# Two y products and three low parts of h move from VectorE to GpSimd in a fused attention and feed-forward layer

## What was changed

The y products of groups 0 and 1 leave VectorE's order and enter GpSimd's, each in two halves of 128x256. The low parts (0,2), (1,2) and (2,2) of h leave VectorE's order and enter GpSimd's; only (3,2) stays on VectorE. The rest of the order of each engine is as it was.

```diff
--- before.py
+++ after.py
@@ -49,7 +49,7 @@
 F_BANKS = [(6, 7)] * (NG - 1) + [(2, 5)]
 
 
-H_LO_POOL = [(g, jp) for g in range(NG) for jp in range(JP) if jp < JP - 1]
+H_LO_POOL = [(g, jp) for g in range(NG) for jp in range(JP) if (g, jp) != (NG - 1, JP - 1)]
 H_LO_DVE = [(g, jp) for g in range(NG) for jp in range(JP) if (g, jp) not in H_LO_POOL]
 
 
@@ -817,14 +817,6 @@
                 nc.vector.scalar_tensor_tensor(num[:, g % 2], halves(TQ_BANK), 1.0, cum_kv[:, g], ALU.add,
                                                ALU.mult).then_inc(num_ready, 1)
 
-            def y_product(g):
-
-                wait(dve, num_ready, g + 1)
-                wait(dve, rec_ready, KC * (g + 1))
-                wait(dve, y_hi, g - 1)
-                wait(dve, y_lo, g - 1)
-                nc.vector.tensor_mul(y[:, g % 2], num[:, g % 2], rec[:, g % 2]).then_inc(y_ready, 1)
-
             def p_product(g):
 
                 wait(dve, u_filled, g + 1)
@@ -936,14 +928,12 @@
             reciprocal_w(0, 1)
             numerator(0)
             kv_tiles(1)
-            y_product(0)
             scan_w(1)
             reciprocal_w(1, 0)
             scan_kv(1)
             reciprocal_w(1, 1)
             numerator(1)
             kv_tiles(2)
-            y_product(1)
             p_product(0)
             scan_w(2)
             scan_kv(2)
@@ -975,12 +965,10 @@
             h_product(1, 0)
             h_product(1, 1)
             p_product(3)
-            h_lo_part(0, 2)
             h_product(1, 2)
             residual2(0)
             statistics2(0)
             residual1(3)
-            h_lo_part(1, 2)
             statistics1(3)
             x1T_lo_part(2)
             variance1(3)
@@ -994,7 +982,6 @@
             statistics2(1)
             h_product(3, 1)
             variance2(1)
-            h_lo_part(2, 2)
             h_product(3, 2)
             h_lo_part(3, 2)
             residual2(2)
@@ -1142,12 +1129,14 @@
             load_int_weights('gate', gate_w, w_gate_t)
             rx_rows(2)
             load_int_weights('up', up_w, w_up_t)
+            y_product(0)
             rqk_tiles(2, 0, TT)
             y_lo_part(0)
             load_int_weights('down', down_w, w_down_t)
             rx_power(2)
             xT_lo_part(3)
             wo_lo_part()
+            y_product(1)
             y_lo_part(1)
             rqk_tiles(3, 0, TT)
             p_lo_part(0)
@@ -1165,15 +1154,18 @@
             minus_mean_rstd1(2)
             h_lo_part(0, 0)
             h_lo_part(0, 1)
+            h_lo_part(0, 2)
             h_lo_part(1, 0)
             p_lo_part(3)
             h_lo_part(1, 1)
             rstd1_rows(3)
             minus_mean_rstd1(3)
+            h_lo_part(1, 2)
             h_lo_part(2, 0)
             rstd2_rows(0)
             minus_mean_rstd2(0)
             h_lo_part(2, 1)
+            h_lo_part(2, 2)
             h_lo_part(3, 0)
             rstd2_rows(1)
             minus_mean_rstd2(1)
```

## The computation

```python
def _L0_attn_ref(x, w_qkv, w_swiglu, w_out):
    qkv = jnp.einsum('btd,ed->bte', rms_norm(x), w_qkv)
    q, k, v = jnp.split(qkv, 3, axis=-1)
    q = rms_norm(q)
    k = rms_norm(k)
    w = jnp.exp(k)
    kv = w * v
    w = jnp.cumsum(w, axis=1)
    kv = jnp.cumsum(kv, axis=1)
    y = kv / (w + 1e-06)
    y = jax.nn.sigmoid(q) * y
    uv = jnp.einsum('bte,fe->btf', y, w_swiglu)
    u, g = jnp.split(uv, 2, axis=-1)
    return x + jnp.einsum('btd,ed->bte', u * jax.nn.silu(g), w_out)
...
def _L0_ffn_ref(x, w_gate, w_up, w_down):     # weights: int32 * (1/127)
    gate = jnp.einsum('bsd,hd->bsh', x, wg)
    up = jnp.einsum('bsd,hd->bsh', x, wu)
    h = jax.nn.silu(gate) * up
    return jnp.einsum('bsh,dh->bsd', h, wd)
x = L0_attn_x
x = _layernorm(x + _L0_attn_ref(x, L0_attn_w_qkv, L0_attn_w_swiglu, L0_attn_w_out), axis=-1)
x = _layernorm(x + _L0_ffn_ref(x, L0_ffn_w_gate, L0_ffn_w_up, L0_ffn_w_down), axis=-1)
```

## Baseline

| | before |
|---|---|
| time, median of 3 runs | 93.24 us (93.19 to 93.89) |
| the profiled execution's own time | 93.0 us |
| its span, slowest core | 91.2 us (cores 89.8 to 91.2) |
| TensorE busy | 78.3 us, 86% |
| VectorE busy | 66.0 us, 72%, 115 instructions |
| ScalarE busy | 54.1 us, 59% |
| GpSimd busy | 53.9 us, 59%, 89 instructions |
| chain that ended last | TensorE 46%, GpSimd 12%, VectorE 10%, issue 9%, ScalarE 8%, DMA 8% of the span |

### One profiled run, no edit

One profiled execution on the slowest core, in us unless ns is written; L12 is line 12 of the kernel. 1 busy time (PEld: TensorE's weight loads), 2 busy tenths in 40 slices (PEclk: granted clock), 3 DMA queues, 4 the chain that ended last, 5 costly groups with the idle time before them and its releaser, 6 DMA issues.

```text
span 91.2 us, 1756 instructions; the slowest of 8 cores (89.8 to 91.2 us)
## 1 busy us (share of the span) xinstructions
PE 78.3 (86%) x608; PEld 59.4 (65%) x608; DVE 66.0 (72%) x115; ACT 54.1 (59%) x129; POOL 53.9 (59%) x89
## 2 busy tenths in 40 slices
PE   4917968699999999797799999999999999999800
PEld 1202334485688466576688798888898899889600
DVE  1028086799999999999979999429394367857770
ACT  5101763999979869943562675748520965795140
POOL 6303279689699829447826237696804218699650
PEclk9999589999999999999999999999999999999998
DMA  1879899100789940000000000000000000003306
GB/s 35 44 279 263 247 384 310 48 0 0 115 93 143 113 65 4 0 4 7 0 0 0 0 0 7 0 0 0 0 0 7 0 0 0 0 0 121 116 13 217
DMA packets 5736, 6.01 MB, mean 66 GB/s; under 512 B 352, under 2 KB 5216, under 8 KB 5728
## 3 DMA queue, kind: packets, MB, share of 16 engines
q1 hardware_dynamic: 4400, 4.72, 18.1%
q0 software_dynamic: 1328, 1.18, 10.2%
HBM read 6.03 MB, written 1.05 MB: 78 GB/s over the span
## 4 chain that ended last, share of the span: by engine, by line
PE 46%; POOL 12%; DVE 10%; issue 9%; ACT 8%; DMA 8%; SPq 2%; POOLq 1%; DVEq 0%; ACTq 0%
PE ps L443 11%; PE ps L440 11%; PE ps L457 9%; DMA qkv_st<-w_qkv_t 8%; PE ps L336 4%; POOL rqk L1056 4%; PE ps L377 3%; ACT junk_x L586 3%; POOL y_l L1076 3%; DVE cum_kv L798 2%; PE ps L372 2%; DVE rec L810 2%; PE ps L371 2%; POOL argqk L1053 2%; DVE num L817 1%
## 5 line engine op out<-in xcount | busy, mean ns | idle before, releaser
L810 DVE RECIPROCAL rec<-cum_w 128x256 f32<-128x256 f32 x8 | 13.9, 1733 | 0.0
L1085 POOL TENSOR_TENSOR h_l<-h,h_h 128x512 f16<-128x512 f32 x8 | 9.6, 1216 | 4.6 <-ACT h_h L641 4.6
L870 DVE SCALAR_TENSOR_TENSOR h<-ps,sil_gate 128x512 f32<-128x512 f32 x12 | 8.2, 684 | 5.6 <-PE ps L443 5.6
L634 ACT ACTIVATE sil_gate<-ps 128x512 f32<-128x512 f32 x12 | 7.2, 596 | 7.0 <-PE ps L443 6.8
L443 PE MATMUL ps<-x1T_l,gate_w 128*128 128x256 f16 x48 | 9.2, 273 | 0.0
L443 PE MATMUL ps<-x1T_l,up_w 128*128 128x256 f16 x48 | 9.2, 273 | 0.0
L440 PE MATMUL ps<-x1T_h,gate_w 128*128 128x256 f16 x48 | 9.2, 273 | 0.0
L440 PE MATMUL ps<-x1T_h,up_w 128*128 128x256 f16 x48 | 9.2, 273 | 0.0
L371 PE MATMUL ps<-y_h,swi_hi 128*128 128x256 f16 x32 | 7.6, 273 | 0.6 <-ACT y_h L615 0.6
L372 PE MATMUL ps<-y_h,swi_lo 128*128 128x256 f16 x32 | 7.6, 273 | 0.0
L457 PE MATMUL ps<-down_w,h_l 128*128 128x256 f16 x48 | 7.5, 273 | 0.0
(11 more groups left out here) (119 smaller groups left out, 229.1 us busy)
## 6 DMA issues: line engine op xcount, KB each, us to landing
x_in<-x SPq DMA_DIRECT2D x4, 256.0 KB, 8.2
qkv_st<-w_qkv_t SPq DMA_DIRECT2D x3, 256.0 KB, 5.3
xT_in<-x_t SPq DMA_DIRECT2D x3, 256.0 KB, 8.8
out<-o_sb SPq DMA_DIRECT2D x3, 256.0 KB, 2.2
swi_st<-w_swiglu_t SPq DMA_DIRECT2D x1, 512.0 KB, 9.1
gate_w<-w_gate_t POOLq DMA_DIRECT2D x1, 384.0 KB, 5.0
up_w<-w_up_t POOLq DMA_DIRECT2D x1, 384.0 KB, 7.3
down_w<-w_down_t POOLq DMA_DIRECT2D x1, 384.0 KB, 6.2
```

The source lines that it names most:

```text
L810: nc.vector.reciprocal(rec[:, g % 2, c, :], cum_w[:, g, c, :]).then_inc(rec_ready, 1)
L870: nc.vector.scalar_tensor_tensor(h[:, g % 2, jp], halves(GU_BANKS[k][1]), DEQ, sil_gate[:, g % 2, jp], ALU.mult, ALU.mult).then_inc(h_read ...
L1085: nc.gpsimd.tensor_sub(h_l[:, g % 2, 2 * jp:2 * jp + 2, :], h[:, g % 2, jp], h_h[:, g % 2, 2 * jp:2 * jp + 2, :]).then_inc(h_lo_pool, 1)
```

## On the chip

Run time went up by 4.6%.

The change makes the kernel slower: 97.94 us median (97.2 to 99.25) against 93.32 us for the kernel before beside it. The ratio is 1.0456, with a 95% interval of 1.0376 to 1.0536, or about 4.3 us; it compares fast executions alone, and so leaves out the 99.25, which is over 1.5% above the fastest execution of this kernel. The profiled execution took 97.86 us, and its slowest core, core 7, has a span of 96.1 us (all cores 92.1 to 96.1).

The account below looks back on a forecast made before the run. The prediction took TensorE to bound the kernel where the change acts last, almost without a gap from 58 us on. It summed 93.24 + 2.6 (new wait) - 0.2 (front half) = 95.6 us, range 94.4 to 96.6.

Parts of the forecast that it names:

- The direction: Whole kernel: slower by over 1% at chance 0.86; within 1% 0.10, faster by over 1% 0.04.
- the main step: TensorE at the low half of h(1,2): GpSimd delivers it at 71.75, wanted at 69.13, a new wait of about 2.6 us.
- What follows hangs on TensorE's order and moves by the same amount: Behind TensorE's wait for h(1,2): all later work shifts by the wait's length, about 2.6 us.
- The wait's own price: TensorE's fixed order at the low part of h(1,2): the late part adds 2.6 us to the time.
- The front half: VectorE gains up to 1.36 us, TensorE and ScalarE get GpSimd's rows 0.6 to 0.9 later; net gain 0.2 us.
- The low parts (0,2) and (2,2) at nothing: These parts of h, moved to GpSimd, land ahead of their use, so they were given no effect.
- The sum: Whole kernel: 93.24 + 2.6 for the wait - 0.2 for the front half = 95.6 us.

## Review

### Why the prediction was wrong

**The direction and the main step held.** The prediction said that the low part of h(1,2), placed behind the statistics of group 3 in GpSimd's order, would land late, at 71.75 us, and leave TensorE waiting about 2.6 us. With this part moved alone it landed at 70.68 + 1.15 = 71.83 us on a core that started like the one before, and the wait is 2.57 us on all eight cores of the changed kernel. It is the main cause: with this one part moved alone, the kernel took 98.06 against 93.83 us (ratio 1.0436), and with the whole change but this part ahead of the statistics it took 93.11 us (ratio 0.9938). GpSimd's load plays no role.

**The step that failed: "What follows hangs on TensorE's order and moves by the same amount".** The work behind the wait did not only move, on some cores it ran slower, and the sum had no term for that. On three of eight cores the granted clock fell from 1.00 to 0.50 (2.4 to 1.2 GHz) behind the wait, for about 3 us; there, pairs of products started 0.43 us apart instead of 0.22. From VectorE's first scan to its first mv2 row, five cores took 59.7 us and these three 61.1 to 61.4, so it costs such a core 61.23 - 59.66 = 1.6 us (1.4 to 1.7 on the three), and since the metric is the slowest of eight cores, a fall on a few of them is enough. With the same wait filled with products of zeros, no clock fell there, all eight cores took 59.7 us between the two marks, and the kernel took 96.03 us, ratio 1.0248 against 1.0456: about 1.9 of the 4.3 us are the clock's, give or take 1 us. 93.3 x 1.0248 = 95.6 us is what the prediction had named, for a kernel in which TensorE only waits; that it meets it so closely is in part luck, as two smaller errors, told below, go opposite ways. The trace of the kernel before does show a low clock behind a wait: TensorE waits 2.02 us for its first weights, until 6.80 us, and the granted clock is 0.50 from 9 to 12 us.

The Trainium skill, page "TensorE: Matmul & The Clock Gate", section on the HAM clock gate, calls the throttled state the default, which activity releases, and warns that the ramp differs from run to run of one kernel. The first agrees with the filled wait, where the clock stayed at 1.00; for the second the trace has a like case, since of eight cores with the same wait the clock fell on three and not on five.

**The wait's own price: 2.74 us, 2.6 forecast.** The order of TensorE moved by 2.74 us, not 2.57: ahead of the wait a group of four products starts 0.44 us behind the last though each takes 0.60, and this overlap of 0.16 us is lost when the next group comes late. With the part moved alone the time between the marks grew by 60.15 - 57.41 = 2.74 us on the cores whose clock stayed up. A small miss.

**The front half: 0.46 us gained, 0.2 forecast.** The size is off by 0.26. The prediction had VectorE's gain and GpSimd's later rows meet at y of group 2; they do meet, but one step behind it, in ScalarE's order. Without the two y products VectorE starts the last reciprocal of group 2 1.20 us earlier, counted from its first scan (20.58 to 19.38). But ScalarE's silu_g of group 1 starts 0.80 us later (21.42 to 22.22), behind the later rqk and y_h, and y_h of group 2 stands behind it in ScalarE's order. So y_h of group 2 starts 0.45 us earlier (23.17 to 22.72), and that is all that gets through. With the y products moved alone, the same 0.45 us is gained.

**The low parts (0,2) and (2,2) at nothing: held.** The part (0,2) took VectorE 1.70 us beside GpSimd's work, and taking it away does free VectorE. But the kernel with all moved parts, well placed, is at the first mv2 row at the same time as that with the y products alone (56.9 us behind the first scan, both), and in both TensorE waits for no other engine from 60 us up to there.

**The sum.** Between the marks: 2.57 + 0.16 - 0.46 = 2.27, measured 59.66 - 57.41 = 2.25 on an undisturbed core; with the clock 3.82 on the slowest. The other 1.0 of the 4.9 us by which the slowest spans of the two profiled executions differ lies ahead of the first scan. It starts at 15.9 to 17.5 us on the cores before, 16.1 to 18.5 after, and 16.1 to 18.6 with one part alone moved. The change touches nothing there. On the slowest core after, TensorE is at clock 0.50 in this stretch where that before is at 1.00, and that accounts for about 0.7 of it; why the clock is low there on one core and not on another stays open. The kernel with the wait filled is slower by 2.3 us in the ratio and by 2.3 us from first scan to first mv2 row (59.7 against 57.4), so this term is not needed there; I take it for chance in the two executions, and no run isolates it.

### What to carry to other kernels

When an operation moves to another engine, look at what stands ahead of it in that engine's order and what that waits for, not at how busy the engine is: the same 1.15 us operation costs nothing ahead of the rows that wait for VectorE and about 4 us behind them. A new wait in a stretch where TensorE never paused can have two prices, its length and what the clock does behind it, and with eight cores the metric takes the worst case of the second.

### What was not expected of the hardware

- An idle time of 2.57 us, after more than 10 us of unbroken work, is followed by 1.2 instead of 2.4 GHz on some cores and not on others: 3 of 8 cores in the changed kernel, 2 of 8 with one part alone moved, none with the wait filled by 2.54 us of products of zeros, and none of 24 cores of the three kernels without the wait. The rows of the waiting cores look alike up to the fall.
- The fall does not start at the same place. On core 7 it comes about 0.3 us before the wait ends, and the first products behind it already run slowly (1.04 us for four, 0.60 before). On core 5 of the kernel with one part moved it comes about 0.8 us after the end of the wait: the first pair takes 0.38 us, the third 0.64.
